# Layer 0 of a three-layer graph attention kernel: Y built once from the global maximum, beside block 0's masks

**Trace summary.** One profiled execution on the slowest core, in us unless ns is written; L12 is line 12 of the kernel. 1 busy time (PEld: TensorE's weight loads), 2 busy tenths in 40 slices (PEclk: granted clock), 3 DMA queues, 4 the chain that ended last, 5 costly groups with the idle time before them and its releaser, 6 DMA issues.

```text
span 708.7 us, 16454 instructions
## 1 busy us (share of the span) xinstructions
PE 598.2 (84%) x6509; PEld 569.7 (80%) x6509; DVE 606.0 (86%) x1417; ACT 500.0 (71%) x891; POOL 91.5 (13%) x87
## 2 busy tenths in 40 slices
PE   3527779888788787589999999978599999999975
PEld 2327769878687686579999999978499999999965
DVE  6998999999999987689798999997789777887782
ACT  4568968979899896557767796766476686676730
POOL 5122110221203211110010122110010000000000
PEclk9998999999999999879999999999699999999998
DMA  8876796977797500001000000000000000000000
GB/s 315 296 262 239 247 362 250 344 277 284 277 351 280 222 1 16 1 1 31 17 2 16 18 17 16 2 1 16 1 16 17 25 23 24 2 24 24 10 1 15
DMA packets 16198, 76.94 MB, mean 109 GB/s; under 512 B 3002, under 2 KB 4346, under 8 KB 7930
## 3 DMA queue, kind: packets, MB, share of 16 engines
q1 hardware_dynamic: 11776, 69.34, 26.1%
q10 hardware_dynamic: 4346, 6.56, 3.1%
HBM read 74.79 MB, written 1.10 MB: 107 GB/s over the span
## 4 chain that ended last, share of the span: by engine, by line
PE 58%; DVE 23%; issue 7%; ACT 6%; POOL 3%; DMA 1%; DVEq 0%; ACTq 0%; POOLq 0%
PE ps L497 55%; ACT signs L675 5%; DVE room L1203 2%; DVE S L1093 2%; DVE room L1183 2%; PE ps L447 2%; DVE oddbits L862 2%; POOL small L562 2%; DVE mask L862 1%; DVE hn L1141 1%; DVE num L1107 1%; DVE S L1098 1%; POOL small L560 1%; DVE mask L874 1%; DVE yf L956 1%
## 5 line engine op out<-in xcount | busy, mean ns | idle before, releaser
L675 ACT ACTIVATE signs<-U,vc 128x512 int8<-128x512 f32 x656 | 411.6, 710 | 20.2 <-DMA U<-u_rows_dram 6.6
L497 PE MATMUL ps<-Y,room 128*128 128x195 bf16 x4096 | 374.0, 252 | 41.4 <-DVE room L1183 34.2
L497 PEld LDWEIGHTS ps<-Y,room 128*128 128x128 fp8e4 x4096 | 358.0, 99 | 53.6 <-issue 36.9
L1203 DVE SCALAR_TENSOR_TENSOR room<-mask,signs 128x512 uint32<-128x512 uint32 x184 | 128.5, 698 | 26.4 <-issue 21.9
L1183 DVE SCALAR_TENSOR_TENSOR room<-mask,room 128x512 uint32<-128x512 uint32 x184 | 130.6, 710 | 0.9
L497 PE MATMUL ps<-Yodd,room 128*128 128x195 bf16 x1024 | 92.4, 251 | 4.6 <-DVE room L1183 2.7
L497 PE MATMUL ps<-room 128*128 128x195 bf16 x1024 | 93.2, 250 | 2.9 <-DVE room L1183 2.9
L497 PEld LDWEIGHTS ps<-Yodd,room 128*128 128x128 fp8e4 x1024 | 89.6, 99 | 5.8 <-DVE room L1183 3.2
L497 PEld LDWEIGHTS ps<-room 128*128 128x128 fp8e4 x1024 | 88.5, 98 | 4.8 <-DVE room L1183 3.6
L1093 DVE TENSOR_REDUCE S<-ps 128x260 f32<-128x780 f32 (+1 forms) x54 | 44.9, 874 | 32.6 <-PE ps L497 32.5
L1039 DVE TENSOR_SCALAR signs<-U,nvc 128x512 uint8<-128x512 f32 x112 | 55.6, 496 | 0.0
(11 more groups left out here) (117 smaller groups left out, 421.9 us busy)
## 6 DMA issues: line engine op xcount, KB each, us to landing
room<-adj_dram SPq DMA_DIRECT2D x64, 1024.0 KB, 7.0
U<-u_rows_dram ACTq DMA_DIRECT2D x24, 256.0 KB, 3.1
X<-x_dram SPq DMA_DIRECT2D x4, 256.0 KB, 4.0
out_dram<-X SPq DMA_DIRECT2D x7, 128.0 KB, 3.0
out_dram<-X SPq DMA_DIRECT2D x2, 64.0 KB, 1.6
rhs<-mlp_w_dram ACTq DMA_DIRECT2D x2, 48.0 KB, 4.4
rhs<-w_dram SPq DMA_DIRECT2D x2, 48.0 KB, 4.5
signs<-wT_dram ACTq DMA_DIRECT2D x1, 48.0 KB, 3.6
```

The source lines that it names most:

```text
L497: last = pe.matmul(bank(u, i)[:, k * PARTS * E1:(k + 1) * PARTS * E1], weights(s, which, jj, i), yhat(layer, j, k), start=(j == 0 and k == ...
L675: last = act.activation(s8[:, jj * BW:(jj + 1) * BW], urow(layer, pair, u), ACT.Sign, bias=vc[:, j:j + 1])
L1203: dve.scalar_tensor_tensor(out=slot(s, 0), in0=edges(pair, g), scalar=bit, in1=signs[:, g % TSLOTS, :], op0=ALU.bitwise_and, op1=ALU.bitwi ...
```

**Timings so far.**

| | before |
|---|---|
| median of 3 runs | 708.31 us (707.71 to 708.62) |
| the profiled execution's own time | 710.47 us |
| its span in the trace | 708.7 us |
| TensorE busy | 598.2 us (84%) |
| VectorE busy | 606.0 us (86%) |
| ScalarE busy | 500.0 us (71%) |
| GpSimd busy | 91.5 us (13%) |

**Reference program.**

```python
# N = 4096 nodes, 64 channels, adj a 4096 x 4096 int32 matrix with few edges
h = relu(layernorm(x))
wh = h @ weight_w                                   # layer 0
e = leaky_relu((wh @ a_src)[:, None] + (wh @ a_dst)[None, :], 0.01)
x = x + softmax(where(adj > 0, e, -1e9), axis=1) @ wh + bias
h = relu(layernorm(x)); h0 = h                      # layers 1 and 2, alpha 0.2
for i in range(2):
    Wh = h @ W[i]; u = Wh @ L1 @ a; v = Wh @ L2 @ a
    e = leaky_relu(u + v.T + lb @ a, 0.2)
    h = 0.2 * h0 + 0.8 * elu(softmax(where(adj > 0, e, -9e15), axis=1) @ Wh)
    outs.append(h)
x = x + concatenate([h0, *outs]) @ mlp_w + mlp_b
```

**Modification.** In layer 0 no group has a scale of its own: the maximum over all columns is found first, then all column factors are made at once, and Y is built from them group by group within block 0, with no `rescale`. VectorE makes layer 0's low parts in GpSimd's place. Layer 0's bias is added by TensorE, by a matmul of a row of ones with the bias behind each projection, and ScalarE copies the projection out of PSUM. VectorE's first conversions of the adjacency run ahead of the maximum and between its steps; ScalarE makes one group of signs ahead of block 0 in place of three, and the row of U for block 1 is fetched later.

```diff
--- before.py
+++ after.py
@@ -70,10 +70,10 @@
 Q_AT, EXP_AT, PRODUCT_AT, HIGH_AT, REST_AT, MID_AT, LOW_AT = 5, 7, 1, 2, 4, 5, 7
 TAKE_AT = 0
 BIAS_AT = 3
-AHEAD = 9
+AHEAD, BY_TOP = 9, 6
 ACT_LATE = 2
 JOIN_LATE = 2
-SIGNS_AT, FIRST_SIGNS = (7, 8), 3
+SIGNS_AT, FIRST_SIGNS = (8,), 1
 TURN_SIGNS, TURN_MASKS, KNOWN = 5, 4, 6
 PRODUCT_FIRST, HIGH_FIRST, REST_FIRST, MID_FIRST, SIGNS_FIRST = (0, 1, 4), (0, 1, 4), (2, 3, 5), (2, 3, 5), (1, 2, 4)
 
@@ -303,6 +303,12 @@
         def slot_of(layer, pair, u, g):
             return g if is_last(pair, u) else g % SLOTS[layer]
 
+        def scales(layer, col):
+            return (layer - 1) * QC + col + 2 if layer else 1
+
+        def y_scaled(layer, m):
+            return (layer - 1) * NG + m + 1
+
         def before(pair, u):
             return (pair, 0) if u else (pair - 1, 1)
 
@@ -446,7 +452,9 @@
                     c = slice(i % 2 * C, i % 2 * C + C)
                     last = pe.matmul(bank(k, 1 + i % 2)[:, at + cols.start:at + cols.stop],
                                      turned_h(layer, pair, u)[c, i // 2 * P:(i // 2 + 1) * P],
-                                     rhs[c, (layer + 1) % LAYERS, cols], start=True, stop=True)
+                                     rhs[c, (layer + 1) % LAYERS, cols], start=True, stop=layer >= 0)
+                    if layer < 0:
+                        last = pe.matmul(bank(k, 1 + i % 2)[:, at:at + C], ones[0:1, :], bias_sb[0:1, :], start=False, stop=True)
                 last.then_inc(projected, 1)
 
             def turn_u(layer, n):
@@ -534,7 +542,10 @@
                             if g == 4:
                                 pe.wait_ge(sum_ready, layer + 1)
                                 pe.matmul(bank(1, 2)[:, 0:C], hwide[:, :], rhs[:, layer, 0:C], start=True, stop=True).then_inc(mean_psum, 1)
-                            pe.wait_ge(y_ready, layer * NG + g + 1)
+                            if layer:
+                                pe.wait_ge(y_ready, y_scaled(layer, g))
+                            else:
+                                pe.wait_ge(y_built, g + 1)
                         pe.wait_ge(pos_ready, G + 1)
                         pe.sem_inc(pe_passed, 1)
                         products(g, range(BT)).then_inc(bits_used, 1)
@@ -577,21 +588,19 @@
                 pool.wait_ge(y_mid, layer * NG + m + 1)
                 pool.tensor_tensor(parts(layer, m, 2), yf[:, m % 2, :, :, :], parts(layer, m, 1), ALU.subtract).then_inc(y_built, 1)
 
-            for m in range(EARLY):
-                low(0, m)
             for layer in range(LAYERS):
                 def product(m, layer=layer):
 
                     n = (layer + 1) * NG + m
                     pool.wait_ge(y_built, n - 1)
-                    pool.wait_ge(bd_ready, (layer + 1) * QC + m + 1)
+                    pool.wait_ge(bd_ready, scales(layer + 1, m))
                     t = slice(m * GT, (m + 1) * GT)
                     for k in range(2):
                         last = pool.tensor_tensor(yf[:, m % 2, :, k, :], Wh[:, t, :], wide(bd[:, k, t], E1), ALU.mult)
                     last.then_inc(y_product, 1)
 
                 for g in range(NG):
-                    if EARLY <= g + 3 < NG:
+                    if layer and EARLY <= g + 3 < NG:
                         low(layer, g + 3)
                 def add(pair, u, layer=layer):
                     first = isinstance(pair, int) and pair == 0
@@ -644,6 +653,9 @@
 
                 if layer < 2:
                     act.copy(by_two(tiles(vu, pair, u), half), made[:, :, :, C:C + 2]).then_inc(vu_ready, 1)
+                if layer < 0:
+                    act.copy(by_two(tiles(vc, pair, u).rearrange("p (t o) -> p t o", o=1), half), made[:, :, :, C:C + 1])
+                if layer < 2:
                     act.copy(by_two(tiles(Wh, pair, u), half)[:, :, :, 0:C], made[:, :, :, 0:C]).then_inc(wh_ready, 1)
 
             def store_u(layer, n):
@@ -677,7 +689,7 @@
 
             def exps(layer, col, m0, m1):
 
-                act.wait_ge(q_ready, layer * QC + col + 1)
+                act.wait_ge(q_ready, scales(layer, col))
                 t = slice(m0 * GT, m1 * GT)
                 act.activation(bd[:, 0, t], vu[:, t, 0], ACT.Exp, bias=qln[:, 0, col:col + 1])
                 act.activation(bd[:, 1, t], vu[:, t, 0], ACT.Exp, bias=qln[:, 1, col:col + 1], scale=ALPHA[layer]).then_inc(bd_ready, 1)
@@ -732,17 +744,13 @@
             for b in range(NB + 1):
                 if b < NB:
                     turn_out(-1, b // 2, b % 2)
+                if b:
+                    project_out(-1, (b - 1) // 2, (b - 1) % 2)
                 if b == 2:
                     copy_first_u(0)
                     store_u(0, 0)
                 if b == 4:
                     fetch(0)
-                if 0 <= b - 2 < EARLY:
-                    exps(0, b - 2, b - 2, b - 1)
-                if 0 <= b - 3 < EARLY:
-                    high(0, b - 3)
-                if 0 <= b - 4 < EARLY:
-                    mid(0, b - 4)
                 if b in SIGNS_AT:
                     act.wait_ge(u_in[0], 16)
                     group_signs(0, 0, SIGNS_AT.index(b), 0)
@@ -750,12 +758,11 @@
                 if not layer:
                     act.wait_ge(u_in[0], 16)
                     copy_first_u(1)
-                exps(layer, EARLY, EARLY, NG)
-                if not layer:
                     store_u(0, 1)
-                    for g in range(len(SIGNS_AT), FIRST_SIGNS):
-                        group_signs(0, 0, g, 0)
-                    fetch(1)
+                    exps(0, 0, 0, NG)
+                    high(0, 0)
+                else:
+                    exps(layer, EARLY, EARLY, NG)
 
                 def first_of_layer(g, layer=layer):
 
@@ -774,17 +781,17 @@
                     if b:
                         act.wait_ge(u_in[at % URING], 16 * (at // URING + 1))
                     for g in range(NG):
-                        if b == 0 and not layer and FIRST_SIGNS <= g + 2 < NG:
-                            group_signs(pair, u, g + 2, layer)
+                        if at == 0 and g >= FIRST_SIGNS:
+                            group_signs(pair, u, g, layer)
+                        if at == 0:
+                            mid(0, g)
+                            if g + 1 < NG:
+                                high(0, g + 1)
                         if b == 0 and layer:
                             first_of_layer(g)
-                        if b == 0 and not layer and EARLY < g + 3 <= NG:
-                            mid(layer, g + 2)
-                        if b == 0 and not layer and EARLY <= g + 3 < NG:
-                            high(layer, g + 3)
                         if b:
                             group_signs(pair, u, g, layer)
-                        if b == 0 and g == (2 if layer else 1):
+                        if b == 0 and g == (2 if layer else 3):
                             act.wait_ge(exps_in, layer + 1)
                             act.activation(ac[:, :, :], ac[:, :, :], ACT.Exp).then_inc(ac_ready, 1)
                         i = b * NG + g - ACT_LATE + AHEAD
@@ -794,7 +801,7 @@
                             store_u(layer, 1)
                         if layer < 2 and b == NB - 1 and g == 6:
                             store_u(layer + 1, 0)
-                        if b < NB - 1 and at and g == (6 if b == 0 else ACT_FETCH_AT):
+                        if b < NB - 1 and g == (6 if b == 0 else ACT_FETCH_AT):
                             fetch(at + 1)
                         if layer < 2 and b >= 2 and g == EXP_AT and b - 2 < EARLY:
                             exps(layer + 1, b - 2, b - 2, b - 1)
@@ -942,7 +949,7 @@
             def product(layer, m):
 
                 n = layer * NG + m
-                dve.wait_ge(bd_ready, layer * QC + min(m, EARLY) + 1)
+                dve.wait_ge(bd_ready, scales(layer, min(m, EARLY)))
                 if n >= 2:
                     dve.wait_ge(y_built, n - 1)
                 t = slice(m * GT, (m + 1) * GT)
@@ -954,6 +961,17 @@
 
                 dve.wait_ge(y_high, layer * NG + m + 1)
                 dve.tensor_tensor(yf[:, m % 2, :, :, :], yf[:, m % 2, :, :, :], parts(layer, m, 0), ALU.subtract).then_inc(y_rest, 1)
+
+            def low(m):
+
+                dve.wait_ge(y_mid, m + 1)
+                dve.tensor_tensor(parts(0, m, 2), yf[:, m % 2, :, :, :], parts(0, m, 1), ALU.subtract).then_inc(y_built, 1)
+
+            def convert_and_join(i):
+
+                convert(i)
+                if i > JOIN_LATE and (i - JOIN_LATE) % 2:
+                    join((i - JOIN_LATE) // 2)
 
             def rescale(layer, m):
 
@@ -975,30 +993,8 @@
                 x4 = by_two(tiles(X, pair, u), half)
                 dve.tensor_tensor(x4, x4, made, ALU.add).then_inc(x_added, 1)
 
-            def first_out(pair, u):
-
-                b = 2 * pair + u
-                dve.wait_ge(projected, b + 1)
-                made = made_of(u, None)
```

(68 more changed lines are left out.)

**Estimate beforehand.** VectorE was taken to bound the kernel where the change acts: 6.0 us net less work, 2 us from column scales, minus 1 us of new waits, about 7 us, giving 701.3 us (696.5 to 707.0).

**After the run.** Slower: a run takes 3.2% more time than it did.

| | before | after |
|---|---|---|
| median, runs side by side | 708.01 us (707.51 to 708.62) | 730.08 us (728.33 to 732.90) |
| span of the profiled execution | 708.7 us | 731.1 us |
| TensorE / VectorE / ScalarE / GpSimd busy | 598.2 / 606.0 / 500.0 / 91.5 us | 627.2 / 593.3 / 501.7 / 77.3 us |

The ratio is 1.0315 (95% interval 1.0286 to 1.0344): 3% slower. VectorE has 12.7 us less to do, TensorE 29.0 us more.

A forecast was written before the change was run, and what follows sets the result against it.

The forecast's parts named there:

- VectorE bounds the stretch ahead of block 0: Ahead of block 0, VectorE was busy 28.55 of 29 us, so what it saves there should stay saved.
- it overlaps with the conversions: Ahead of block 0, ScalarE's front copies of Wh were said to overlap with conversions; no time was put on them.
- the 7 us forecast: Net gain on VectorE by the last masks of block 0: 6.0 + 2 - 1, about 7 us.
- the forecast 74: Block 0's last masks, which began at 81.07 us before, should begin near 74 us.
- 8 us less work: VectorE's work: 6.0 us net from rescalings, additions and low parts, plus an estimated 2 us from column scales.
- 1 us more waiting: VectorE's new waits, for the last of nine adj loads and group by group for ScalarE: about 1 us.
- the rescalings: 16 rescalings of Y removed from VectorE: 7.9 us less.
- the eight low parts: Low parts that GpSimd made, added to VectorE at about 0.79 us each: 6.3 us more.
- the additions: 16 additions taking Wh out of PSUM, at 0.274 us each, removed from VectorE: 4.4 us less.
- column scales: On VectorE, six sets of column scales become one: estimated 2 us less.
- the maximum's row: VectorE was to wait for the last of nine adj loads before this row, within about 1 us of new waits.
- The risk that the prediction named: Block 0: ScalarE in lockstep with VectorE, two more us of waiting per group, kernel about 717 us; slower given 0.08.

**Why the prediction was wrong.**

**The step that failed: a term was missing from the sum.** The prediction held that VectorE bounds the stretch ahead of block 0 (the first 512 rows of layer 0) and summed what VectorE loses and gains, about 7 us less; of the move of Wh's copy to ScalarE it said that it overlaps with the conversions. It had no term for TensorE, though the change puts a bias matmul behind each of 32 projections. These are the main cause: with them, and so the bias, left out the kernel took 702.80 us (ratio 0.9917), with them 730.08 (1.0315), and adding such matmuls alone to the kernel before, with results that nobody reads, gave 721.88 (1.0201).

**Why 32 small matmuls weigh so much.** Alone in count they would not: with each bias matmul given 64 rows in place of one, the eight matmuls of a block (four projections, four for the bias) take 1.96 us. With bias matmuls of one row, in alternation with the 64 rows of the projections, the eight take 4.94 us, since then every one, the projections too, takes 0.62 us; the granted clock is 1.00 in this stretch before and after. Over eight blocks TensorE needs 8 x (4.94 - 1.05) = 31.1 us more; its busy time grew by 29.0. VectorE had had about 3.6 us of work per block to hide a projection of 1.05; with 4.94 us and a transpose of 0.62 us per block TensorE paces, is busy for 29.00 of 29 us, and VectorE waits 32.9 us. Block 0's first mask moved from 49.30 to 67.53 us; without the bias matmuls it moved to 40.22.

**The rest of the forecast came close, in part by luck.** The kernel without the bias matmuls gained 0.83% by its ratio, or 5.9 us of the 709.44 us that the kernel before took on that chip, against the 7 us forecast; its last mask of block 0 began at 76.25 us, against the forecast 74 and the 81.07 before. The 7 us stood for 8 us less work and 1 us more waiting. In that run VectorE was busy 593.6 us in place of 606.0, 12.4 less, and idle 6.6 us more, so two misses nearly cancel.

Of the work, the rescalings took the 7.9 us forecast, the eight low parts 5.5 us and not 6.3, and the additions 3.8 us and not 4.4. The largest term that was missing is the 18 joins of the adjacency's masks, which took 12.2 us in place of 15.1. In the kernel before, three of them began within 0.31 us of the start of a low part on GpSimd and took 1.62 to 1.65 us each, as here:

```profile
42.83 1.13 POOL L578 TENSOR_TENSOR Y<-yf,Y 128x520 bf16<-128x520 f32 x1 [1.59 <-ACT Y L695]
42.86 1.65 DVE L874 TENSOR_TENSOR mask<-mask,oddbits 128x512 uint32<-128x512 uint32 x1
...
51.82 0.68 DVE L874 TENSOR_TENSOR mask<-mask,oddbits 128x512 uint32<-128x512 uint32 x1
```

The other five of that line in the first 120 us took 0.66 to 0.68 us, and in that run, with the low parts on VectorE, all 18 take 0.67 to 0.69; that GpSimd held up the three was not tried by itself. Most of the rest is column scales and copies out of PSUM.

Of the waiting, VectorE now stands 4.8 us for loads of the adjacency ahead of block 0, 2.9 us of it behind the maximum's row, ahead of which the prediction had put the last load, and 1.5 us for the last Wh. Block 0 starts 49.30 - 40.22 = 9.1 us earlier in this run and lasts 44.13 us in place of 38.39, so 3.3 us are left at its end. In it VectorE is busy 38.68 us against 35.25, as work was moved into it, and idle 5.5 against 3.1. One block later the gain is 6.1 us (the next sums are read at 110.17, not 116.28), as VectorE waits 0.2 us in that block in place of 2.7.

**The risk that the prediction named** was ScalarE in lockstep with VectorE within block 0, at 2 us of waiting per group. Block 0 did grow, by 5.7 us, but by the same with and without the bias matmuls, and even so the kernel without them is faster. The lockstep does not show: VectorE's rests and low parts have 0.0 us of waiting before them. It waits for ScalarE in block 0 at conversions of the adjacency alone, before and after (total us, times, longest):

```profile
DVE mask L871 <- ACT oddbits L704: 1.9, 1, 1.9
DVE mask L878 <- ACT oddbits L716: 4.0, 2, 2.6
```

**What the cause is made of.** That the results are added onto columns just written is excluded: with the one-row matmuls added to the kernel before, into PSUM columns that nobody reads, each matmul took 0.62 us just the same. Two runs put two projections, one on operand partitions 0 to 63 and one on 64 to 127, ahead of their two bias matmuls, and differ in the rows of the bias matmuls, one or 64: 2.49 and 1.90 us a block. With 64 rows, this order or the change's made no difference (1.90 and 1.96). With one row it halved the cost (4.94 to 2.49), as it halved the number of changes between one and 64 rows. So the price hangs on the changes: a stretch of one or of two matmuls with the same number of rows takes 0.62 us, of four 1.05, of eight 1.90 to 1.96. The half of the partitions does not set it: in the change the bias row is always on partition 0, so that a step from a bias matmul to a projection leads to the same half or to the other, and each matmul took 0.62 us. The Trainium skill, TensorEngine Tiling (Array Packing), section Key Properties, states that a change of tiling mode drains TensorE, and its section Available Configurations lists 64 and 32 rows as different row tilings; the trace agrees, with 0.62 us for each such stretch. Whether the mode or the number of rows as such counts was not tried, and the trace does not name the mode; nor was a pair of equal matmuls within one half.

**What to carry to other kernels.**

Work that is taken off the engine that paces lands on another, and that engine's new time per step must be set against what hid it: here 4.94 us beside 3.6. A bias by a matmul of one row is not free between matmuls of more rows; given as many rows as its neighbours, through a tile of 1/64, the same eight matmuls took 1.96 us and the kernel 705.57 us in place of 730.08. That brings it level with the kernel before (ratio 0.9984, interval 0.9968 to 1.0001) and is still dearer than no bias matmuls (0.9917), as VectorE then waits 8.9 us for the last Wh in place of 1.5. Price an operation that a diff adds by its neighbours, not by its size.
